# Fixed-point feed-forward stage: one step moved between ScalarE and VectorE, first tiles and three borders reordered

**Profile.** The page is one execution under the profiler, slowest core; times in us unless marked ns, Lnnn a source line. Parts: engine busy times, 40 slices in busy tenths (PEclk is TensorE's granted clock), DMA queues, the critical chain, the costliest instruction groups (busy, mean ns, idle before and its releaser), DMA issues.

```text
span 932.8 us, 22344 instructions
## 1 busy us (share of the span) xinstructions
PE 885.0 (95%) x8507; PEld 636.7 (68%) x8507; DVE 630.7 (68%) x1626; ACT 463.7 (50%) x974; POOL 92.3 (10%) x73
## 2 busy tenths in 40 slices
PE   5899999999989999999999989999999998979996
PEld 4467666767668889889888746666666675645553
DVE  4769888878863343333334567898888886378997
ACT  3356576757544211111122327566666663568884
POOL 1100101010100000000000000101001000023442
PEclk9789999999989999999999979999999998889999
DMA  6767677677756443444442564565754643000001
GB/s 154 144 154 157 152 160 156 144 150 152 153 135 193 181 139 136 139 170 144 139 162 79 108 129 92 97 125 137 168 111 83 118 82 63 3 0 1 18 19 35
DMA packets 106711, 109.20 MB, mean 117 GB/s; under 512 B 22735, under 2 KB 98059, under 8 KB 106507
## 3 DMA queue, kind: packets, MB, share of 16 engines
q1 hardware_dynamic: 103291, 105.84, 47.7%
q10 hardware_dynamic: 3316, 1.95, 0.8%
HBM read 60.32 MB, written 1.64 MB: 66 GB/s over the span
## 4 chain that ended last, share of the span: by engine, by line
PE 77%; DVE 14%; issue 3%; ACT 3%; DMA 2%; DVEq 0%; SPq 0%; POOL 0%; ACTq 0%
PE st_ps L981 12%; PE rows_ps L887 9%; PE o_ps L920 8%; PE st_ps L903 7%; PE st_ps L966 6%; PE rows_ps L966 6%; PE st_ps L773 5%; PE st_ps L777 4%; DVE rowmax L1334 4%; PE a_ps L839 4%; PE o_ps L831 4%; DVE expert_w L1607 2%; PE a_ps L843 2%; PE a_ps L870 2%; DVE expert_w L1628 2%
## 5 line engine op out<-in xcount | busy, mean ns | idle before, releaser
L1334 DVE TENSOR_REDUCE rowmax<-rows_ps 100x1 f32<-100x361 f32 x512 | 247.7, 524 | 57.7 <-PE rows_ps L887 56.8
L577 ACT ACTIVATE probs<-st_ps 128x400 f32<-128x400 f32 (+1 forms) x384 | 165.5, 511 | 108.5 <-PE st_ps L903 107.9
L887 PE MATMUL rows_ps<-stack 96*128 96x361 bf16 x512 | 136.0, 335 | 13.8 <-DVE rowmax L1334 10.0
L494 POOL TENSOR_TENSOR parts<-krest,parts 128x722 bf16<-128x722 f32 x32 | 48.7, 1522 | 720.4 <-ACT parts L550 525.1
L981 PE MATMUL st_ps<-expert_w,stack 128*100 x512 | 116.0, 379 | 0.0
L903 PE MATMUL st_ps<-stack 99*128 99x100 bf16 x1536 | 99.3, 215 | 5.5 <-DMA stack<-mT 4.0
L903 PEld LDWEIGHTS st_ps<-stack 99*128 99x128 bf16 x1536 | 87.4, 102 | 24.1 <-DMA stack<-mT 5.6
L887 PEld LDWEIGHTS rows_ps<-stack 96*128 96x128 bf16 x512 | 42.4, 101 | 89.6 <-issue 41.1
L650 ACT ACTIVATE stack<-stack 128x800 f32<-128x800 f32 x32 | 27.9, 870 | 143.1 <-DVE stack L1402 143.1
L981 PEld LDWEIGHTS st_ps<-expert_w,stack 128*100 128x100 f32 x512 | 83.0, 167 | 22.5 <-issue 0.5
L920 PE MATMUL o_ps<-probs,v 128*32 128x100 f32 (+1 forms) x3072 | 91.6, 257 | 0.0
(11 more groups left out here) (166 smaller groups left out, 1329.1 us busy)
## 6 DMA issues: line engine op xcount, KB each, us to landing
stack<-parts SPq DMA_DIRECT2D x256, 172.9 KB, 4.4
stack<-in_e_w SPq DMA_DIRECT2D x21, 1024.0 KB, 5.2
parts<-in_e_w SPq DMA_DIRECT2D x11, 1024.0 KB, 5.3
expert_w<-in_e_w SPq DMA_DIRECT2D x16, 512.0 KB, 4.2
context<-in_ctx SPq DMA_DIRECT2D x32, 192.0 KB, 3.5
context<-in_ctx SPq DMA_DIRECT2D x32, 78.8 KB, 3.0
context<-in_ctx SPq DMA_DIRECT2D x32, 64.0 KB, 2.2
expert_w<-in_f_w SPq DMA_DIRECT2D x2, 1024.0 KB, 6.8
```

Source lines behind the costliest of these rows:

```text
L494: pool.tensor_tensor(parts[n % 2][:, 5, :, S:SW], krest[:], parts[n % 2][:, 3, :, S:SW], ALU.subtract)\
L577: act.activation(probs[c % P_BUFS][0:rows, kt, :], st_ps[0:rows, kt, 0:CHUNK * S], ACT.Exp, scale=SCALE).then_inc(exp_done, 1)
L887: pe.matmul(rows_ps[:, j, 0:SC], stack[r][0:SROWS, of_head(h, 0, 128)], stack[r][0:SROWS, of_head(h, S, SC)], start=True, stop=True).then_ ...
L1334: dve.tensor_reduce(rowmax[:, h:h + 1], rows_ps[0:S, j, 0:SC], AX.X, ALU.max)\
```

**Timings so far.**

- time, median of 3: 932.62 us (931.2 to 935.52)
- profiled execution, its own time: 934.87 us
- its span: 932.8 us
- mean granted TensorE clock: 0.961
- busy: PE, PEld, DVE, ACT, POOL: 885.0, 636.7, 630.7, 463.7, 92.3 us
- 440 to 530 us (experts): PE busy of 90 us: 90.00 us
- 790 to 830 us (end of the second attention): PE, DVE, ACT busy of 40 us: 31.91, 19.45, 22.57 us, clock 0.87
- 830 to 933 us (last feed-forward): PE, DVE, ACT, POOL busy of 103 us: 93.14, 92.20, 72.19, 40.61 us, clock 0.98

**Task.**

```python
x = x + tanh(g_xattn[0]) * xattn0(layernorm(x), ctx, mask)
x = x + tanh(g_ffn[0])   * top2_of_8_experts(layernorm(x))      # weights per batch from the mean row
x = x + tanh(g_xattn[1]) * xattn1(layernorm(x), ctx)            # with biases and an output projection
h = fix(layernorm(x) @ w1 + b1)                                 # fix: round to 2**-8
y = interp(h, points every 0.25, gelu(points))                  # chord between the segment's two ends
x = x + tanh(g_ffn[1]) * fix(fix(y) @ w2 + b2)
```

**Modification.** In the last feed-forward, the hidden bias and the rounding become one VectorE step that reads PSUM (`fix_input`); the segment moves from VectorE to ScalarE; `raw` and its step go. The first four hidden tiles, two input steps and the first segments are put among the last attention batch's steps; the three groups are normalised at tiles 4, 6 and 8 and turned at 6, 8 and 10; sums, final transposes and final additions move to other tiles. The first expert's product is issued whole ahead of the last scores. The first routing weights are spread later, into `a_ps`. The last expert output goes behind the second attention's first row maxima.

```diff
@@ ScalarE, last feed-forward
-                def add_bias(k):
-                    act.wait_ge(fh_made, k + 1)
-                    act.activation(raw[p], rows_ps[:, f % H_BANKS, 0:N], ACT.Identity, bias=fb1[:, f:f + 1])
-                def fix(k):
-                    act.activation(fixed[p], raw[p], ACT.Identity, bias=round_bias[:]).then_inc(fixed_made, 1)
+                def segment(k):
+                    act.wait_ge(fixed_made, k + 1)
+                    act.activation(seg[p], fixed[p], ACT.Identity, bias=round_bias[:]).then_inc(seg_made, 1)
...
+                read_sums(2 * B - 1)
+                segment(0)
+                segment(1)
+                segment_ends(0)
+                read_oT(2 * B - 1)
+                segment_ends(1)
+                for k in range(2, TILES):
+                    segment(k)
+                    if k == 2:
                         root(7)
                     segment_ends(k)
-                    if 2 <= k < 5:
-                        read_group(1, k - 2)
+                    if k in (6, 8, 10):
+                        read_group(1, (k - 6) // 2)
+                    if k >= FT and k % FT in (LAG, LAG + 1):
+                        read_sum(k // FT - 1, k % FT - LAG)
@@ TensorE
                 def turn_sums(n):
+                    if n == B - 3:
+                        pe.wait_ge(weight_ready, 1)
...
-                        if n == B - 2:                       # weighted_sums
-                            pe.wait_ge(weight_ready, 1)
...
                     if r == 0:                               # spread_weights
-                        pe.wait_ge(qf_made, B)
-                        pe.wait_ge(oT4_made, B - 2)
+                        pe.wait_ge(krest_made, B)
+                        pe.wait_ge(o_made, B - 3)
+                        place = a_ps[0:S, 0, at]
...
                     if s == B:                               # step
                         if layer == 0:
-                            first_product(0, (0,))
+                            first_product(0)
...
-                    if s == B - 1 and layer == 0:            # ahead of row_scores(b, 1)
-                        spread_weights(0)
...
+                    if s == B - 1 and layer == 0:            # ahead of row_scores(b, 5)
+                        spread_weights(0)
...
-                for b in range(B, 2 * B + 2):
+                for b in range(B, 2 * B + 1):
                     step(1, b)
-                for k in range(TILES + LAG):
-                    if H_BANKS <= k < TILES:
+                turn_sums(2 * B - 1)
+                hidden_tile(2)
+                turn_o(2 * B - 1)
+                hidden_tile(3)
+                project_out(2 * B - 1)
+                for k in range(LAG, TILES + LAG):
+                    if k < TILES:
                         hidden_tile(k)
-                    if 4 <= k < 7:
-                        turn_group(1, k - 4)
-                    if k >= LAG:
-                        output_tiles(k - LAG)
-                    if k >= FT and k % FT == 6:
-                        turn_outputs(k // FT - 1)
+                    if k in (6, 8, 10):
+                        turn_group(1, (k - 6) // 2)
+                    output_tiles(k - LAG)
+                    if k >= 2 * FT and k % FT == 0:
+                        turn_outputs(k // FT - 2)
@@ VectorE
                     if rows:                                 # step
                         row_max(b, 0)
+                    if b == B and layer == 1:
+                        add_output(31)
+                        add_eps(5, xo_steps, 7 * B)
...
-                add_output(31)
-                add_eps(5, xo_steps, 7 * B)
-                invert(5)
-                for b in range(B, 2 * B + 2):
+                for b in range(B, 2 * B):
                     step(1, b)
-                def segment(k):
-                    dve.wait_ge(fixed_made, k + 1)
-                    dve.tensor_scalar(seg[p], fixed[p], ROUND + SEG / 2, SEG_ROUND, ALU.subtract, ALU.add)
+                def fix_input(k):
+                    dve.wait_ge(fh_made, k + 1)
+                    dve.tensor_scalar(fixed[p], rows_ps[:, f % H_BANKS, 0:N], fb1[:, f:f + 1], ROUND - SEG / 2,
+                                      ALU.add, ALU.add).then_inc(fixed_made, 1)
...
+                fix_input(0)
+                fix_input(1)
+                normalise_sums(2 * B - 2)
+                read_out(2 * B - 2)
+                normalise_sums(2 * B - 1)
...
+                offset(0)
+                offset(1)
+                read_out(2 * B - 1)
...
+                rise(0)
+                make_chord(0)
+                for k in range(2, TILES + 2):
                     if k < TILES:
-                        segment(k)
+                        fix_input(k)
+                    fix_hidden(k - 2)
+                    if k <= TILES:
                         rise(k - 1)
+                    if FT <= k < TILES and f in (LAG + 1, LAG + 2):
+                        fix_sum(q - 1, f - LAG - 1)
                     if k < TILES:
                         offset(k)
-                    if k == 0:
+                    if k == 3:
                         invert(7)
-                    if k < 3:
-                        normalise_group(1, k)
-                    if 1 <= k <= TILES:
+                    if k in (4, 6, 8):
+                        normalise_group(1, (k - 4) // 2)
+                    if k <= TILES:
                         make_chord(k - 1)
-                    if q >= 1 and k < TILES and f >= 6:
-                        add_final(q - 1, f - 6)
+                    if k >= 2 * FT and f < PAIRS:
+                        add_final(q - 2, f)
```

More of the change, by code:

```diff
@@ L171, in flamingo_kernel @@
         PAIRS = QUAD // 2
-        f_w1, f_w2, wo1, bo1, oT, biased, raw, fixed, seg, g0, g1, chord, hidden, sums, y = carve(
-            (G * F, FT * C, G * C, C, G * S, C) + 6 * (DEEP * N,) + (RING_H * N, G * N, G * N))
+        f_w1, f_w2, wo1, bo1, oT, biased, fixed, seg, g0, g1, chord, hidden, sums, y = carve(
+            (G * F, FT * C, G * C, C, G * S, C) + 5 * (DEEP * N,) + (RING_H * N, G * N, G * N))
         f_w1 = f_w1.rearrange("p (g n) -> p g n", g=G)
@@ L181, in several @@
             return [piece[:, i * size:(i + 1) * size] for i in range(count)]
-        raw, fixed, seg, g0, g1, chord = [several(piece, DEEP, N) for piece in (raw, fixed, seg, g0, g1, chord)]
+        fixed, seg, g0, g1, chord = [several(piece, DEEP, N) for piece in (fixed, seg, g0, g1, chord)]
         hidden = several(hidden, RING_H, N)
@@ L293, in flamingo_kernel @@
         fh_made = sem("fh_made")
-        raw_made = sem("raw_made")
         fixed_made = sem("fixed_made")
@@ L700, in _ @@
                 root(5)
-                for b in range(B, 2 * B + 2):
+                for b in range(B, 2 * B + 1):
                     step(1, b)
-                def add_bias(k):
-                    f, p = k % FT, k % DEEP
-                    act.wait_ge(fh_made, k + 1)
-                    act.activation(raw[p], rows_ps[:, f % H_BANKS, 0:N], ACT.Identity, bias=fb1[:, f:f + 1])\
-                        .then_inc(raw_made, 1)
-                def fix(k):
+                def segment(k):
                     p = k % DEEP
-                    act.wait_ge(raw_made, k + 1)
+                    act.wait_ge(fixed_made, k + 1)
                     if k >= DEEP:
                         act.wait_ge(offset_made, k - DEEP + 1)
-                    act.activation(fixed[p], raw[p], ACT.Identity, bias=round_bias[:]).then_inc(fixed_made, 1)
+                    act.activation(seg[p], fixed[p], ACT.Identity, bias=round_bias[:]).then_inc(seg_made, 1)
                 def segment_ends(k):
@@ L943, in spread_weights @@
                     if r == 0:
-                        pe.wait_ge(qf_made, B)
-                        pe.wait_ge(oT4_made, B - 2)
+                        pe.wait_ge(krest_made, B)
+                        pe.wait_ge(o_made, B - 3)
+                        place = a_ps[0:S, 0, at]
                     else:
                         pe.wait_ge(logits_read, 2)
-                    pe.matmul(o_ps[0:S, at], ones[0:1, 0:S], weight_row[:, at], start=True, stop=True)\
+                        place = o_ps[0:S, at]
+                    pe.matmul(place, ones[0:1, 0:S], weight_row[:, at], start=True, stop=True)\
                         .then_inc(spread, 1)
@@ L1006, in hidden_tile @@
                     if k >= H_BANKS:
-                        pe.wait_ge(raw_made, k - H_BANKS + 1)
+                        pe.wait_ge(fixed_made, k - H_BANKS + 1)
                     if f == 0 and q >= 1:
@@ L1080, in step @@
                         scores_T(m, 0)
[L1081 to L1085, removed]
+                    if s == B and layer == 1:
+                        hidden_tile(1)
                     if project:
@@ L1167, in _ @@
                         turn_context(B + 1)
-                for b in range(B, 2 * B + 2):
```

(83 more changed lines are left out.)

**Effect.** Faster: a run takes 0.68% less time than it did.

The changed kernel takes 927.40 us (median of 7 runs, 926.37 to 929.63), the kernel before 932.49 us (median of 7 runs beside it, 930.85 to 935.52). The ratio is 0.9932, with a 95% interval from 0.9906 to 0.9957: 5.1 us less.

What follows compares the result with a forecast made beforehand. The last feed-forward stage was taken as bound by a loop of two gelus on ScalarE and GpSimd's subtraction, plus hand-overs. Borders 1 and start 4, steady rate nothing: 932.6 - 1 - 4 = about 928 us, range 920 to 936.

Steps and rivals of the forecast that it cites:

- Borders: At the first two borders, moving the weight spread, first product and last output removes small TensorE gaps: 1 us together.
- Start: Last feed-forward stage's first tiles: VectorE reaches tile 2 near 825 instead of 832; later groups and gelu-table reload return 3; net 4 us.
- Steady rate: Last feed-forward stage: 2.80 us a tile before, 2.9 after, or 2.7 without the stalled step; no net gain expected.
- The segment step waits for GpSimd's subtraction: Last feed-forward stage, before: VectorE's L1607 seems to wait out the subtraction, taking 0.899 us where the alike L1636 takes 0.361.
- End unchanged: Last feed-forward stage's final tail: the change leaves its time as before.
- The strongest way to the other side: Last stage: L1636 waits for GpSimd every tile, extras unhidden; 3.1 us a tile, 30 tiles cost 9, 937 us; slower: 0.16.

**Why the prediction was right, and which of its steps were not.**

The change made the kernel 5.1 us faster, 932.49 to 927.40. **The main cause lies in the last feed-forward stage: the input step moved to VectorE together with the new order of its first tiles. By the traces, the stage from the last statistics (the end of the attention) to the end takes 104.5 us in place of 108.5.** Two further runs with the stage as changed took 104.5 and 104.9 us there; the old stage was traced once. Neither part does this by itself. With the moved step alone the kernel took 939.98 us, and with the new order (borders and all) but the old step 935.10 us; both are slower than before. The first eleven tiles take 40.6 us with both, 43.9 before, 49.9 with the moved step alone and 46.5 with the order alone.

What each half lacks is read from the traces. In the old order, TensorE waits 7.9 us for the moved step (2.2 us for the old one before), since VectorE's queue holds the groups' normalisation ahead of it; TensorE's clock was also at its lower level for 20.4 us there, and the two are not separated. In the new order, the old step lets ScalarE stand for the next hidden tile, 13.2 us in all, before it takes the gelus behind it; another order of ScalarE's queue with the old step was not run. Most of the gain hangs on GpSimd's subtraction of the two gelus: with it left out of both kernels (one run each) the stage takes 100.3 us in the old and 100.0 in the new one, 0.4 us apart instead of 4.0.

The total was forecast at 928, with a gain of 1 us at the borders, 4 us at the start, and nothing in the steady rate. Term by term:

- **Borders, 1 us for fewer gaps on TensorE: not shown.** The stretch over both borders took 302.77 us before and 302.97 after. Putting the border moves back gave 928.85 us, with an interval that overlaps that of the whole change. Whether they are worth anything up to 1.5 us stays open.
- **Start, 7 us for VectorE's earlier first tiles less 3 us for the later groups and a table reload: about right in size.** From the last statistics, VectorE's first step of tile 2 came after 1.2 us in place of 7.7, so 6.5 us earlier; by tile 11 the lead was 3.2 us. The attention's tail ahead of them was 0.65 us shorter, but runs with unchanged code there spread over 20.5 to 21.5 us, so that part isn't shown. The prediction took the gain for the order's own; here it needs the moved step too: with the old step in the new order the lead was 5.6 us at tile 4, and by tile 11 a loss of 2.7 us.
- **Steady rate, no gain: wrong.** Eight tiles fell from 23.4 to 22.4 us, 2.0 us over tiles 11 to 28. This too took both parts: with the moved step alone eight tiles took 23.2 us, why is not shown, and with the new order alone 23.4. Two errors stood behind it. I counted 24 tiles between two segment steps where there are 23: the rate before was 67.3 / 23 = 2.93 us a tile with its extras, and not 2.80. And I gave the new loop over two tiles (input step, segment, gelus, subtraction, three VectorE steps and a stalled rounding) 5.8 us, where the trace has 5.18. The input step was put at 0.55 us, by no row, and took 0.62. The subtraction was put at its stretched mean of 1.34 us and took 1.03. Three VectorE steps were put at 3 x 0.56, but follow one another in 1.46. The stalled rounding adds only 0.14 us after the subtraction's end and not 0.36.
- **The segment step waits for GpSimd's subtraction: right, and shown.** With the subtraction left out, the segment step that took up to 1.20 us takes 0.365. What I did not see is the floor under it: without the subtraction, eight tiles take 22.37 us both in the kernel before and in the kernel after, and 22.4 us is the sum of TensorE's matmuls and transposes. The change reached that floor, so the steady rate has no more to give on VectorE or ScalarE.
- **End unchanged: wrong by 1.2 us.** Tiles 28 to 31 take 8.06 us in place of 6.89. In the trace, the path of the last tile from VectorE's first step to the last rounding takes 5.76 us in place of 4.50: ScalarE's segment now lies on it, and a final addition of 0.75 us stands ahead of the last rounding. With sums and additions back at their old tiles, tiles 28 to 31 took 8.30 us, so the additions are not enough to explain it; the segment on the path (1.32 us from VectorE's step to the gelus in place of 0.56) is there in that run too, and the path took 5.54 us. No run takes the segment alone off this path.

The strongest way to the other side that the prediction named was 3.1 us a tile and 937 us, because the last rounding waits for the subtraction. The wait came (0.609 us in place of 0.361), but the tile still took less than before.

The total came out right to 1 us partly by luck, because errors cancelled: a steady gain of 2.0 us that was missed, against 1.2 us lost at the end, 0.8 us less at the start and 1 us at the borders that isn't shown.

On the wait, the Trainium skill ("SBUF — State Buffer", section "Who interferes with whom") says that VectorE and GpSimd share one pair of ports under an exclusive lock, which a `tensor_scalar` from SBUF can take, and that an instruction with at most one SBUF input outside the two-port modes doesn't contend. The traces agree, though they don't show the lock itself: `tensor_scalar` steps that read SBUF stretch from 0.36 to 1.20 us beside the subtraction, and the step that reads PSUM stays between 0.62 and 0.64 us in all 32 tiles.

**What to carry to other kernels.**

Look for a short step that is long in most of its instances and short in some (1.20 us in 17 of 32 and 0.36 in ten here): it may wait for another engine without a semaphore, and close a loop that no wait row shows. Leaving the suspected partner out shows it. When a step moves to another engine, the release of its buffer moves into that engine's queue, so what stands ahead of it there must be ordered anew; half of such a change can cost more (7.6 us here, a part of it by TensorE's lower clock) than the whole gains. Before a loop is shortened, add up the other engines' work over the same tiles: TensorE's 22.4 us stood only 1.0 us under the old rate. Count tiles by an instruction that occurs once in each, from the first one on, before a rate is taken from two times of a chain.

**What the runs showed of the hardware.**

- The subtraction itself depends on what VectorE runs when it arrives. It took 1.37 us where it came 0.09 us after the start of a VectorE step with two SBUF inputs (869.53 against 869.44, before), and 1.03 us where such a step was nearly over (868.87, with one that began at 868.41 and took 0.56, after). It seems to wait such a step out; no run tests this by itself.
- The same code before the last stage took 236.72 us in one profiled execution and 234.34 in another, for 14 batches of attention. In the last 17 us of that stretch the granted clock was 0.80, a mix of the levels 1.2 and 2.4 GHz, in the one, and over the same work 1.00 in the other; ahead of it, both were at 0.79 for 16 us. Two single traces can differ by this much without any change.
- With the moved step alone, TensorE's granted clock stood at 0.50 from 818.4 to 838.8 us while TensorE waited for VectorE again and again; four matmuls of a hidden tile took 3.04 us there and 1.51 where the clock was 1.00.
